# Criss-cross attention: the values laid out by pixels, with column tiles of four columns and all channels

**Trace summary.** How to read it: one execution, slowest core, us unless ns; L and a number is a source line. 1 busy time by engine, 2 the same in 40 slices (tenths; PEclk the granted TensorE clock), 3 DMA queues, 4 the chain that set the end, 5 groups by cost and what they waited for, 6 DMA issues and landing times.

```text
span 544.0 us, 10394 instructions; the slowest of 8 cores (534.5 to 544.0 us)
## 1 busy us (share of the span) xinstructions
PE 440.9 (81%) x3903; PEld 291.2 (54%) x3903; DVE 381.7 (70%) x690; ACT 261.8 (48%) x620; POOL 94.8 (17%) x138
## 2 busy tenths in 40 slices
PE   1679999999998999997899999999868787773000
PEld 0244544455544555453577777777867777773000
DVE  3888998999857888887477777776767676773000
ACT  2357767777775666663566566656631110210000
POOL 1012231222242222201011111111123212100000
PEclk9989999999999999999999999999999887988555
DMA  7447877787554788877598888878999999998998
GB/s 198 132 134 184 227 218 214 219 213 228 157 160 119 207 223 229 223 201 189 138 265 205 229 231 219 209 218 227 257 255 250 237 237 246 250 236 309 362 350 370
DMA packets 118658, 122.06 MB, mean 224 GB/s; under 512 B 6480, under 2 KB 112464, under 8 KB 117584
## 3 DMA queue, kind: packets, MB, share of 16 engines
q1 hardware_dynamic: 89664, 76.65, 51.9%
q10 hardware_dynamic: 28944, 44.75, 28.3%
HBM read 76.55 MB, written 44.83 MB: 223 GB/s over the span
## 4 chain that ended last, share of the span: by engine, by line
PE 60%; DMA 12%; DVE 9%; ACT 5%; issue 3%; ACTq 1%; SPq 0%; DVEq 0%
PE bank L1081 27%; PE pair L1202 12%; PE pair L1066 10%; DMA col_tile<-v_dram 9%; PE pair L1247 4%; PE pair L1100 3%; ACT col_exp L720 2%; DVE xl_mid L804 2%; DMA wv_in<-in_wvT 2%; PE pair L1177 2%; ACT xh_mid L611 1%; DMA v_tile<-v_dram 1%; DVE stats L943 1%; DVE planes L1041 1%; ACTq L596 1%
## 5 line engine op out<-in xcount | busy, mean ns | idle before, releaser
L1202 PE MATMUL pair<-roww,v_tile 128*128 128x192 f16 x864 | 75.4, 246 | 5.9 <-DMA v_tile<-v_dram 3.8
L1202 PEld LDWEIGHTS pair<-roww,v_tile 128*128 128x128 f16 x864 | 71.6, 98 | 11.2 <-DVE roww L1003 4.3
L817 DVE SCALAR_TENSOR_TENSOR v_tile<-bank,v_tile 128x512 f16<-128x512 f32 x72 | 49.2, 684 | 29.2 <-ACT v_tile L656 28.6
L1247 PE MATMUL pair<-colw,col_tile 96*128 96x96 f16 x960 | 55.0, 218 | 14.7 <-issue 10.5
L656 ACT ACTIVATE v_tile<-bank 128x512 f16<-128x512 f32 x72 | 42.5, 591 | 43.4 <-PE bank L1081 42.2
L1041 DVE SCALAR_TENSOR_TENSOR planes<-pair,u_col,planes 128x384 f32<-128x384 f32 x80 | 46.6, 610 | 20.6 <-PE pair L1247 20.2
L1016 DVE SCALAR_TENSOR_TENSOR planes<-pair,u_row,planes 128x384 f32<-128x384 f32 x96 | 55.5, 613 | 6.9 <-PE pair L1202 3.3
L1247 PEld LDWEIGHTS pair<-colw,col_tile 96*128 96x128 f16 x960 | 50.2, 105 | 17.2 <-issue 13.3
L629 ACT ACTIVATE planes<-planes,gbv 128x384 f32<-128x384 f32 x96 | 50.9, 604 | 0.0
L604 ACT ACTIVATE xh<-planes,sc_tab 128x1536 f16<-128x1536 f32 x24 | 37.8, 1576 | 25.2 <-DVE sc_tab L792 25.2
L797 DVE SCALAR_TENSOR_TENSOR xl<-planes,sc_tab,xh 128x768 f16<-128x768 f32 x48 | 46.6, 1010 | 0.7 <-ACT xh L604 0.7
(11 more groups left out here) (145 smaller groups left out, 854.8 us busy)
## 6 DMA issues: line engine op xcount, KB each, us to landing
v_dram<-v_tile SPq DMA_DIRECT2D x72, 256.0 KB, 3.9
col_tile<-v_dram SPq DMA_DIRECT2D x48, 384.0 KB, 17.2
out<-planes ACTq DMA_DIRECT2D x8, 2304.0 KB, 27.9
planes<-in_x ACTq DMA_DIRECT2D x40, 384.0 KB, 4.9
v_tile<-v_dram SPq DMA_DIRECT2D x52, 256.0 KB, 5.6
planes<-in_x SPq DMA_DIRECT2D x32, 384.0 KB, 5.2
x_mid<-in_x ACTq DMA_DIRECT2D x28, 256.0 KB, 4.8
row_exp_dram<-row_st SPq DMA_DIRECT2D x24, 144.0 KB, 4.1
```

The lines of the kernel that those rows point to most:

```text
L817: dve.scalar_tensor_tensor(out=v_tile[tile_slot(q)][:, :, 1, :], in0=v_ps[q % 2].rearrange("p (g c) -> p g c", g=CH), scalar=1.0 / P_SCALE ...
L1202: last = pe.matmul(into[:, j * S:(j + 2) * S], v[:, g, half, :], roww[b % 2][:, a, 2 * j:2 * j + 2, :].rearrange("p s n -> p (s n)"), star ...
L1247: last = pe.matmul(c_ps[t % CB][:, r * S:(r + 1) * S], v[:, r, half, :], colw[j % CW][:, a, r * S:(r + 1) * S], start=i == 0, stop=i == 2)
```

**Starting point.**

| | before |
|---|---|
| time, median of 3 (us) | 545.79 |
| profiled execution: its own time / span of its slowest core (us) | 545.9 / 544.0 |
| spans of the 8 cores (us) | 534.5 to 544.0 |
| PE, PEld, DVE, ACT, POOL busy (us) | 440.9, 291.2, 381.7, 261.8, 94.8 |
| DMA: MB, mean GB/s | 122.06, 224 |
| chain that ended last: PE, DMA, DVE, ACT | 60%, 12%, 9%, 5% |
| output writes in the last stage, MB each and us to landing | 8 x 2.3, 27.9 |

**Computes.**

```python
q = einsum('nchw,oc->nohw', x, wq) + bq
k = einsum('nchw,oc->nohw', x, wk) + bk
v = einsum('nchw,oc->nohw', x, wv) + bv
e_row = einsum('ncyx,ncyi->niyx', q, k)
e_col = einsum('ncyx,ncix->niyx', q, k)          # the diagonal is set to -1e30
attn = softmax(concatenate([e_row, e_col], axis=1), axis=1)
a_row, a_col = attn[:, :96], attn[:, 96:]
out = einsum('niyx,ncyi->ncyx', a_row, v) + einsum('niyx,ncix->ncyx', a_col, v)
return gamma * out + x
```

**Change tried.** v_dram goes from chunk-major (chunk, pixel, 256 halves) to pixel-major (pixel, 4 x 256 halves). A column tile has 4 columns of all chunks in place of 8 columns of one chunk, and the ring has 5 slots in place of 11. Slot 0 lies on wv_hi and wv_lo and is loaded column by column; the four others interleave: column r of slot i lies beside column r of the other slots. One tile is asked for before the row stage ends, the others after it.

```diff
-CS = 11
+CS = 5
-WIDE = 2
-TILES = STEPS // WIDE
-PAIR = CH * WIDE
...
-        v_dram = nc.dram_tensor("v_dram", (CH, PX, 2 * P), F16, kind="Internal").ap()
+        v_dram = nc.dram_tensor("v_dram", (PX, CH * 2 * P), F16, kind="Internal").ap()
...
-        v_cols = v_dram.rearrange("g (y x) e -> g y x e", x=S)
+        v_cols = v_dram.rearrange("(y x) e -> y (x e)", x=S)
...
-        COL_T = WIDE * L * 2 * P * 2
-        slots = [addr(t) for t in (wv_hi, wv_lo)] + [RING + k * COL_T for k in (5, 0, 1, 2, 3, 4, 6, 7, 8)]
-        col_tile = [at(f"col_tile{i}", [S, WIDE * L, 2, P], F16, a) for i, a in enumerate(slots)]
+        COLUMN = CH * 2 * P
+        col_apart = at("col_apart", [S, L, CH, 2, P], F16, addr(wv_hi))
+        col_ring = at("col_ring", [S, L, CS - 1, CH, 2, P], F16, RING)
+        col_tile = [col_apart[:, :, :, :, :]] + [col_ring[:, :, i, :, :, :] for i in range(CS - 1)]
...
-                sp.dma_start(v_dram[:, b * BL + j * P:b * BL + (j + 1) * P, :].rearrange("g p e -> p g e"),
-                             v_tile[tile_slot(q)][:, :, :, :].rearrange("p g h c -> p g (h c)"))\
+                sp.dma_start(v_dram[b * BL + j * P:b * BL + (j + 1) * P, :],
+                             v_tile[tile_slot(q)][:, :, :, :].rearrange("p g h c -> p (g h c)"))\
...
             def load_col_tile(t):
-                j, g = divmod(t, CH)
                 if t >= CS:
-                    sp.wait_ge(s_cavg, WIDE * (t - CS + 1))
-                sp.dma_start(col_tile[t % CS][:, :, :, :].rearrange("p l h c -> p l (h c)"),
-                             v_cols[g, :, j * WIDE * L:(j + 1) * WIDE * L, :]).then_inc(s_cin[t % CS], 16)
+                    sp.wait_ge(s_cavg, CH * (t - CS + 1))
+                if t % CS:
+                    sp.dma_start(col_tile[t % CS].rearrange("p l g h c -> p l (g h c)"),
+                                 v_cols[:, t * L * COLUMN:(t + 1) * L * COLUMN].rearrange("p (l e) -> p l e", l=L))\
+                        .then_inc(s_cin[t % CS], 16)
+                else:
+                    for r in range(L):
+                        sp.dma_start(col_tile[0][:, r, :, :, :].rearrange("p g h c -> p (g h c)"),
+                                     v_cols[:, (t * L + r) * COLUMN:(t * L + r + 1) * COLUMN]).then_inc(s_cin[0], 16)
...
-            for t in range(3):
-                load_col_tile(t)
+            load_col_tile(0)
             sp.wait_ge(s_rw, NB)
             load_col_exp(3)
-            sp.wait_ge(s_ravg, CH * (NB - 2))
-            load_col_tile(3)
-            sp.wait_ge(s_ravg, CH * (NB - 1))
-            load_col_tile(4)
-            load_col_tile(5)
             sp.wait_ge(s_ravg, CH * NB)
-            for t in range(6, TILES):
+            for t in range(1, NB):
                 load_col_tile(t)
...
# ACT, the output
-                act.wait_ge(s_ckept, STEPS - PAIR + WIDE * (g + 1))
+                act.wait_ge(s_ckept, STEPS - CH + g + 1)
...
# PE and DVE, the column steps
-                pair, g, part = t // PAIR, t % PAIR // WIDE, t % WIDE
-                j = WIDE * pair + part
+                j, g = divmod(t, CH)
...
-                if g < 2 and part == 0 and pair + 1 < NB // WIDE:
-                    turn_col_weights(WIDE * (pair + 1) + g)
+                if g == 0 and j + 2 < NB:
+                    turn_col_weights(j + 2)
```

More of the change, by code:

```diff
@@ L222, in criss_cross @@
         colw = [at(f"colw{i}", [S, 2, BL], F16, COLW_AT + i * BLOCK) for i in range(CW)]
-        COL_T = WIDE * L * 2 * P * 2
-        slots = [addr(t) for t in (wv_hi, wv_lo)] + [RING + k * COL_T for k in (5, 0, 1, 2, 3, 4, 6, 7, 8)]
-        assert len(slots) == CS and RING + 9 * COL_T <= exp_slots[3]
-        col_tile = [at(f"col_tile{i}", [S, WIDE * L, 2, P], F16, a) for i, a in enumerate(slots)]
+        COLUMN = CH * 2 * P
+        assert addr(wv_lo) == addr(wv_hi) + L * COLUMN
+        assert RING + (CS - 1) * L * COLUMN * 2 <= exp_slots[3]
+        col_apart = at("col_apart", [S, L, CH, 2, P], F16, addr(wv_hi))
+        col_ring = at("col_ring", [S, L, CS - 1, CH, 2, P], F16, RING)
+        col_tile = [col_apart[:, :, :, :, :]] + [col_ring[:, :, i, :, :, :] for i in range(CS - 1)]
         def by_line(ps):
@@ L416, in load_v @@
                     sp.wait_ge(s_ravg, CH * (b - 2))
-                sp.dma_start(v_tile[slot][:, :, :, :].rearrange("p g h c -> p g (h c)"),
-                             v_dram[:, b * BL + j * P:b * BL + (j + 1) * P, :].rearrange("g p e -> p g e"))\
+                sp.dma_start(v_tile[slot][:, :, :, :].rearrange("p g h c -> p (g h c)"),
+                             v_dram[b * BL + j * P:b * BL + (j + 1) * P, :])\
                     .then_inc(s_vin[slot], 16)
@@ L672, in col_weights_hi @@
                 if i >= CW:
-                    act.wait_ge(s_cavg, PAIR * ((i - CW) // WIDE + 1))
+                    act.wait_ge(s_cavg, CH * (i - CW + 1))
                 act.activation(colw[i % CW][:, 0, :], cw_ps[i % 2], ACT.Copy, scale=g_col[:, 0:1]).then_inc(s_cwhi, 1)
@@ L1043, in _ @@
                     .then_inc(s_ckept, 1)
-                if g < 2 and part and pair + 1 < NB // WIDE:
-                    col_weights_lo(WIDE * (pair + 1) + g)
+                if g == 0 and j + 2 < NB:
+                    col_weights_lo(j + 2)
         @block.tensor
@@ L1240, in _ @@
                     pe.wait_ge(s_cwlo, j + 1)
[L1241 to L1244, removed]
+                    pe.wait_ge(s_cin[j % CS], 16 * (j // CS + 1) * (1 if j % CS else L))
                 for r in range(L):
                     for i, (half, a) in enumerate(((0, 0), (0, 1), (1, 0))):
-                        last = pe.matmul(c_ps[t % CB][:, r * S:(r + 1) * S], v[:, r, half, :],
+                        last = pe.matmul(c_ps[t % CB][:, r * S:(r + 1) * S], col_tile[j % CS][:, r, g, half, :],
                                          colw[j % CW][:, a, r * S:(r + 1) * S], start=i == 0, stop=i == 2)
                 last.then_inc(s_cavg, 1)
-                if g < 2 and part == 0 and pair + 1 < NB // WIDE:
-                    turn_col_weights(WIDE * (pair + 1) + g)
+                if g == 0 and j + 2 < NB:
+                    turn_col_weights(j + 2)
 def kernel(**inputs):
```

**Predicted.** The tiles' arrival was taken to bound the column stage. Row stage's end -2, lost prefetch +4 and smaller packets -5 gave -3 us, with some 2 us more from a mixed stream: 541 us, range 528 to 552.

**Effect.** New time over old: 1.0133, so slower.

The kernel became slower: 552.99 us (median of 4 runs) against 545.03, a ratio of 1.0133 with a 95% interval of 1.0073 to 1.0193, or about 7 us. The profiled execution took 552.25 us; its slowest core, core 4, has a span of 550.5 us. The mean span of the eight cores went from 538.9 to 545.1 us.

A forecast was written before the change was run, and what follows sets the result against it.

The forecast's parts named there:

- The column stage waits for its tiles: Column stage, from about 405 us: DMA engines full at 240 to 252 GB/s, so the tiles' arrival bounds it.
- The smaller prefetch: Before the row stage ends: 1.57 MB less asked for, 6 us at 250 GB/s, of which 4 us were charged.
- The 2 KB packets: Column stage: tile packets going from 4 KB to 2 KB raise the rate from 245 to 260 GB/s, 5 us back.
- a mixed stream: An extra gain of some 2 us, added to the sum of -3 to reach 541 us.
- About 2 us come back at the end of the row stage: End of row stage: of PE's 3.8 us wait for v_tile about 2 us come back, helped by fewer tile loads.
- The output behind the stage stays: After the column stage: the output, 50 us of writes, was to stay as it was.
- The way to the other side: Column stage: 192 KB row pitch or packet number keeps 240 GB/s or below, prefetch loss paid in full: 552 us.

**Why the prediction was wrong.**

The forecast was 541 us, 3 to 5 us faster; the kernel took 552.99 us, 1.33% slower. The largest cause, shown from both sides, is the time in which the DMA engines have nothing to do around the beginning of the column stage: 4.1 us after the change against 0.4 before (mean of the eight cores). Asking for as many bytes early as before the change brought 3.5 us of the some 7 us back (the stage itself became 4 us shorter), and asking late in the old kernel, with nothing else changed, cost it 3.4 us.

- *The column stage waits for its tiles, so DMA time there is kernel time.* Right. Lost DMA time at the start came through to the end in both directions.
- *The smaller prefetch, 0.79 MB in place of 2.36 MB, costs 4 us.* Right in mechanism and size: 3.7 us more idle time, and 3.4 to 3.5 us in the two runs that moved the prefetch. The ring's interleaving caused it: with a column of every slot lying on memory that the row stage still reads, no whole tile of the ring can be loaded before that stage ends. It can be loaded column by column, which is what the run that asked for eight more columns early did. On this the Trainium skill (Perfetto Trace Analysis, DMA Optimizations) says that splitting DMAs may let some of them start sooner; that run agrees, with 3.5 us.
- *The 2 KB packets raise the rate from 245 to 260 GB/s, 5 us back, and a mixed stream some 2 us more.* This step failed, and it turned the sign. In place of 7 us gained, the rate between 420 and 475 us fell from 264.5 to 253.4 GB/s (mean of the cores), which takes about 3 us of the stage's 7.6 more. The step had two faults. It took the rate of the old kernel from its slowest core, 240 to 252 GB/s, where the eight cores had 243 to 276 in the same run; the 260 that it hoped for was less than the mean that was already there. And it read the 270 GB/s of the stretch from 390 to 400 us, where values, exponentials and tiles are mixed, as an effect of packet size; over the eight cores that stretch moved 264 GB/s, no more than the column stage, so the distance that the step built on was that of one core. With the tiles in 4 KB packets again, the kernel stayed at 1.0153 of the time before, with 256 GB/s: between 2 and 4 KB the size made no difference that could be measured in time. The Trainium skill (Perfetto Trace Analysis, DMA Optimizations) says that batching small transfers into larger ones, such as 2 KB into 4 KB or 8 KB, can improve throughput a lot. What grew here were the packets inside loads of 768 KB, and with 256 against 253 GB/s and no gain in time these runs show no such improvement; the measurement decides.
- *About 2 us come back at the end of the row stage.* Right, as far as the traces tell: PE's wait for values fell from 4.6 to 2.9 us and the column stage began 1.5 us earlier (means of the cores), though between the slowest cores of the two traces the wait went from 3.8 to 4.3 us. The size is uncertain, as after the change the start lies between 398 and 407 us on the single cores, and in the other runs with the new layout it came 0.6 to 1.1 us earlier than before. Between 386 and 396 us, where values are read in 2 KB packets in place of 512 bytes, the rate was 281 GB/s against 264, and 275 to 282 in the other runs with the new layout; so the larger packets of the values are the likely cause. Fewer tile loads beside them may be a part of it, since the old kernel with the late prefetch waited 3.5 us; no run changed the packets of the values alone.
- *The output behind the stage stays.* It did: from the first output on, the kernel takes 54 us before and after (mean of the cores). The joint before it, between the last tile and the first output, was left out of the sum. The DMA engines idle there for 6.6 us instead of 5.7. Taking the last two tiles chunk by chunk, so that the first output leaves six steps before the end instead of three, lowered that to about 5 us. With the early columns and this order together the kernel came to 1.0048 of the time before.
- *The way to the other side: the wide row pitch or the packets' number leaves the rate low, and the lost prefetch is paid in full, 552 us.* Its time came out, but in part by luck. It set the lost prefetch at its full 6 us and let the rate stay as it was; measured were 3.4 to 3.5 us for the prefetch, about 3 us for a rate that fell, and about 1 us at the end of the stage, less what the earlier start gave. Its reasons for the rate did not hold: reading at the old pitch of 48 KB gave 245.5 GB/s and no measurable gain (1.0039 against 1.0048), and the packets are judged above. The Trainium skill (DMA: Bandwidth & Descriptors, Latency and other measured facts) lists copies that become slower as the row pitch grows from 512 KiB to 4 MiB. No run here has such a pitch, and 192 KB was not slower than 48 KB.

What stays open is the lower rate, some 3 us of the stage. With the columns asked for early and the last steps reordered, the rate is 252 GB/s and 2.6 us of the kernel's loss are left. Neither the packets, nor the pitch, nor the late start brings it about alone; packets of 4 KB and the pitch of 48 KB were not tried together. Tiles of twice the size in a ring of less than half the slots remain as candidates; they were not tried by themselves. In the kernel with the early columns and the new order this ring shows about 1 us of idle DMA time after 418 us: it is full until PE, which had to wait for the first tile of the ring to be complete, is done with it.

**What to carry to other kernels.**

When a stage waits on DMA, look at what the queue holds at the moment that the stage begins: here 2.7 us more in which the engines had nothing to do cost 3.4 us, and 2.9 us less gave 3.5 us back. A layout that spreads every buffer over memory with different owners makes all buffers come free with the last owner, unless the loads are split along the same lines. Take a rate from all cores before building a gain on it: the slowest core of the run before was some 21 GB/s below the mean of the eight.

**What the runs showed of the hardware.**

The busy share of the DMA engines does not tell their rate: in one run of the kernel before, from 420 to 475 us, cores at a share of 1.04 moved between 243 and 276 GB/s. A share near 0 in a stage that waits on DMA was lost time, as from 404 to 406 us on core 4 of the kernel after, with 0.11 and 0.00; a share above 1 says only that there was work.

PE's clock fell after the waits. In the kernel after, PE of core 4 had 0.04 us of work from 399 to 402, while it waited for values, and from 404 to 406 us, at the end of the row stage, the granted clock was 0.50. It fell again with the missing tiles: PE was busy for 1.28 of the 5 us from 410 to 415, and from 415 to 420 the granted clock was 0.50, the level of 1.2 GHz. The twelve matmuls of a step then took 1.16 us where they took 0.67 at full clock, as the timeline of PE on this core shows (start us, busy us):

```profile
413.72 1.12 PE L1241 MATMUL pair<-colw,col_ring 96*128 96x96 f16 x12 [4.52 <-DMA col_ring<-v_dram]
...
416.24 1.16 PE L1241 MATMUL bank<-colw,col_ring 96*128 96x96 f16 x12
...
421.50 0.67 PE L1241 MATMUL bank<-colw,col_ring 96*128 96x96 f16 x12
```
